# Row maxima of a global attention in pairs of 64-row matmuls, batched beside the value steps, with one pool of seven accumulator banks

## The chip, the cores and the metric

One Trainium2 chip, one of its cores. The metric is the device time of one execution in microseconds (us); lower is better. The engines are TensorE (PE, with its weight loads as PEld), VectorE (DVE), ScalarE (ACT), GpSimd (POOL) and SyncE (SP, which starts the transfers). Each runs its own queue of instructions in order, and they meet through semaphores. TensorE writes to eight accumulator banks of 128 partitions x 512 fp32 values, which VectorE and ScalarE read.

## The reference

The input is four images of 64 channels on 56 x 56 pixels, 3136 tokens each. Three blocks follow one another; the change touches the second.

```
h = window_attention(x)                      # shifted 4 x 4 windows, 8 heads
n = layernorm(h)                             # per token, 64 channels
q, k, v = n @ Wq.T, n @ Wk.T, n @ Wv.T       # one head of 64, all 3136 tokens of the image
energy = q @ k.T                             # 3136 x 3136 per image
att = softmax(energy, axis=-1) * 64 ** -0.5
h = h + att @ v
out = h + layernorm(experts(layernorm(h)) + layernorm(h)) * gamma + beta   # top 2 of 8 experts
```

The softmax needs, for each query, a number near the maximum of its row of energies, to be taken off before the exponential. Any number close to it serves, since the shift cancels in the division.

## The kernel before, in words

**Tiles and units.** The 3136 tokens of an image are held in 25 tiles of 128 (the last one half empty). Five tiles make a unit of 640 queries (`UT`, `UTOK`, halves `HF` of 320), five units an image (`UPB`), 20 units in all (`UNITS`).

**Window stage.** A pipeline of six stages over the units computes the window attention and the normalised tokens. Its last step stores each token twice in fp16, a high part in columns 0 to 62 and a low part in columns 64 to 126 of `xnu`, with a one in columns 63 and 127 (`split`, L1017; `scaled_tokens`, L1074). `tokens_turn` (L796) transposes the five tiles of a unit (L803) and ScalarE copies them to `xt` (L601). So `xt` holds, for each token, the high part in rows 0 to 63 and the low part in rows 64 to 127.

**Global stage.** Wq and Wk are multiplied into one 64 x 64 matrix, of which `a3` holds three parts. Per unit i the work consists of jobs and steps:

- Q (`q_proj`, L826; two halves): three matmuls of 320 columns; ScalarE copies the result to fp16 as `qh` (`q_high`, L632, L636) and VectorE stores the remainder as `ql` (`q_low`, L1154, L1157).
- M (`q_max`, L833, L839; 35 a unit): for one of the five query tiles and one of seven blocks of 448 keys (`KC`), one matmul of 128 rows x 128 queries x 448 keys, followed by a maximum over the keys on VectorE (`k_max`, L1159, L1163). `top` (L1171) reduces the seven numbers of each query and stores the negative in `zm`.
- T (`max_rows`, L841, L852; two halves): turns the negated maxima into rows; VectorE adds them to row 63 of `qh` (`q_shift`, L1165, L1169), against which the ones of `xt` stand.
- E (`energies`, L864, L874): for one of the 25 key tiles and each half of the queries, two matmuls of 320 columns (`qh` and `ql`). ScalarE takes the exponential into `p32` (L658), which has ten buffers.
- V (`values`, L877, L885): two fp32 matmuls per key tile, one for each half of the queries, each on 64 of the array's columns, accumulated in bank 4 over the 25 key tiles. An fp32 matmul shows as two records, so five V are 20 records.
- F (`finish`, L857, L861): after ScalarE has copied the sums out (`unnorm`, L638, L645), five fp32 matmuls with Wv; VectorE divides, adds to `h` (`close`, L1178, L1183 to L1189) and begins the layer norm of the third block (`close_norm`, L1191, in six stages; L1001, L1003 and so on). After the last unit of an image VectorE also sums its tokens (L1216).

**The order.** A table `jobs` (L306 to L328) fixes at which step g of 500 (20 units x 25 key tiles) each job stands; `LEAD` = 34 steps lie ahead of the first energies. Per step TensorE issues the energies of step g, then the jobs of g (mostly one or two M), and after every fifth step (`GROUP`) the five value steps of the group before (L889 to L897). VectorE and ScalarE walk the same table (L1194 and L647). M, Q, T and F share three banks (5, 6 and 7) in turn (`job_bank`, `JOBS`): a job waits until the third job before it has been read (`xslot`, L821). Energies use banks 0 to 3 in turn and wait for the exponential of four halves before (L871). No DMA runs in this stage except the loads of the expert weights at its start.

**After it** the expert stage runs: router, selection of the expert weights, and per unit two matmul layers. Its first layer (L973) also works on 64 rows of the array at a time: `xt3[0:64]` with one set of columns, `xt3[64:128]` with another, fp32. L932 and L944 are whole-array fp32 matmuls around it.

Of the kernel before, what the change touches and what calls it, by code (L numbers as in the profile page):

```python
# [24 lines left out]
UT = 5  # L25
# [10 lines left out]
KC = 448  # L36
NKC = NTOK // KC
# [46 lines left out]
def vit_tower(nc, x, wts, Wq, Wk, Wv, Wr, br, W1, b1_t, W2, fb2, gamma, beta, cst, out, tok):  # L84
    ctx = ExitStack()
    with ctx:
# [62 lines left out]
        CLOSE = TILES + GROUP + 2  # L149
        TAIL = 2  # L150
        LEAD = 34
        JOBS = 3
# [6 lines left out]
        mxk = [cut(UT * NKC).rearrange("p (t k) -> p t k", k=NKC) for _ in range(2)]  # L159
# [146 lines left out]
        jobs, njobs, maxima_jobs, shift_job, finish_job = {}, 0, {}, {}, {}  # L306
        for g in range(-LEAD, UNITS * TILES):
            jobs[g] = []
            for j in range(UNITS):
                k = g - TILES * j  # L310
                for n in range(UT * NKC):
                    if k == 2 - LEAD + n * TILES // (UT * NKC):
                        jobs[g].append(("M", j, n, njobs))
                        njobs += 1
                        maxima_jobs[j] = njobs
            for j in range(UNITS):
                k = g - TILES * j
                if k == CLOSE and j < UNITS - 1:
                    finish_job[j] = njobs
                    jobs[g].append(("F", j, 0, njobs))  # L320
                    njobs += 1
                for kind, first, step in (("T", shift_job, -3), ("Q", {}, -LEAD)):
                    if k == step:
                        first[j] = njobs
                        for hf in range(2):
                            jobs[g].append((kind, j, hf, njobs))
                            njobs += 1
        finish_job[UNITS - 1] = njobs  # L328
# [23 lines left out]
        def job_bank(idx):  # L352

            return bank[5 + idx % JOBS]
# [196 lines left out]
        def _(a):  # L551
# [80 lines left out]
            def q_high(i, hf, idx):  # L632
                if i >= 3 and hf == 0:
                    a.wait_ge(S["energies_ready"], 2 * TILES * (i - 2))
                a.wait_ge(S["job_computed"], idx + 1)
                a.activation(qh[i % 3][:, HF * hf:HF * hf + HF], job_bank(idx)[:, 0:HF], ACT.Copy).then_inc(S["query_high"], 1)  # L636

            def unnorm(i):  # L638

                a.wait_ge(S["step_added"], (i + 1) * TILES)  # L640
                if i >= 1:
                    a.wait_ge(S["job_computed"], finish_job[i - 1] + 1)
# [4 lines left out]
            for g in range(-LEAD, UNITS * TILES):  # L647
                for kind, i, n, idx in jobs[g]:
                    if kind == "Q":
                        q_high(i, n, idx)  # L650
                if g >= 0:
                    if g % TILES == GROUP and g > TILES:
                        unnorm(g // TILES - 1)
                    if g >= NP:
                        a.wait_ge(S["step_added"], g - NP + 1)
                    for hf in range(2):
                        a.wait_ge(S["energies_ready"], 2 * g + hf + 1)
                        a.activation(p32[g % NP][:, HF * hf:HF * hf + HF], bank[(2 * g + hf) % 4][:, 0:HF], ACT.Exp, scale=sc[:, 1:2]).then_inc(S["exp_ready"], 1)  # L658
# [42 lines left out]
        def _(t):  # L701
# [94 lines left out]
            def tokens_turn(u):  # L796
# [5 lines left out]
                for i in range(UT):  # L802
                    l = t.transpose(bank[2][:, :].bitcast(F16)[:, i * 128:i * 128 + 128], xnu[:, i, :], id16[:, :])  # L803
# [17 lines left out]
            def xslot(idx):  # L821
                if idx >= JOBS:
                    t.wait_ge(S["job_used"], idx - JOBS + 1)
                return job_bank(idx)

            def q_proj(i, hf, idx):  # L826
                bk_ = xslot(idx)
# [5 lines left out]
            def q_max(i, n, idx):  # L833
                tt, kc = n // NKC, n % NKC
                bk_ = xslot(idx)
                c0 = i // UPB * TILES * 128 + kc * KC
# [4 lines left out]
            def max_rows(i, hf, idx):  # L841

                t.wait_ge(S["maxima_ready"], i + 1)
                bk_ = xslot(idx)
# [12 lines left out]
            def finish(i, _, idx):  # L857
                t.wait_ge(S["sums_copied"], 2 * i + 2)
                bk_ = xslot(idx)
# [4 lines left out]
            def energies(i, k):  # L864
                s = i * TILES + k
                if k == 0:
                    t.wait_ge(S["job_used"], shift_job[i] + 2)
                kt = i // UPB * TILES + k
                for hf in range(2):
                    n = 2 * s + hf  # L870
                    if n >= 4:  # L871
                        t.wait_ge(S["exp_ready"], n - 3)
                    for j, q in enumerate((qh, ql)):
                        l = t.matmul(bank[n % 4][:, 0:HF], xt[:, kt * 128:kt * 128 + 128], q[i % 3][:, HF * hf:HF * hf + HF], start=j == 0, stop=j == 1)  # L874
                    l.then_inc(S["energies_ready"], 1)

            def values(s):  # L877

                i, k = s // TILES, s % TILES
# [8 lines left out]
            serve = {"Q": q_proj, "M": q_max, "T": max_rows, "F": finish}  # L888
# [479 lines left out]
```

## Time and profile before

| | |
|---|---|
| median of 3 runs | 1237.11 us (1235.6 to 1240.67) |
| the profiled execution | 1235.23 us |
| its span, first to last instruction | 1233.3 us |
| TensorE matmuls busy | 1103.2 us (89% of the span) |
| VectorE busy | 831.2 us (67%) |
| ScalarE busy | 706.3 us (57%) |
| GpSimd busy | 218.6 us (18%) |
| mean granted TensorE clock | 0.962 of full speed |

Times are in us unless marked ns. A matmul record lasts longer than its share of the array, since matmuls are pipelined; the distance from one start to the next is what it costs. The granted clock is a share of full speed: 1.00 is 2.4 GHz, and stretches at 1.2 GHz pull the mean down. The chain of waits is the chain of work that ended last, followed back from the last instruction to what released it.

### The profile page before, as it was taken

Reading aid. Unit: us, or ns where it says so; the run is one execution under the profiler, and the core shown is the slowest. Engines: PE = TensorE matmul, PEld = TensorE weight load, DVE = VectorE, ACT = ScalarE, POOL = GpSimd, SP = SyncE. Lnnn points to the kernel's source line nnn. Section 1 sums busy time; section 2 is a strip of 40 time slices with the busy share of each in tenths; the row PEclk is TensorE's granted clock in tenths of the full one; section 3 lists DMA queues with packets and bytes.
Section 4 is the critical chain, followed back from the end, with each engine's and each line's share of the span. In section 5 each row is a group of like instructions: output and inputs, shape, how many; then the busy total and the mean of one; then the engine's idle time right before and its main releaser. Section 6 shows DMA issues by size and latency. Waiting matters only on the chain.

```text
span 1233.3 us, 28433 instructions
## 1 busy us (share of the span) xinstructions
PE 1103.2 (89%) x11605; PEld 677.4 (55%) x11605; DVE 831.2 (67%) x1812; ACT 706.3 (57%) x1583; POOL 218.6 (18%) x258
## 2 busy tenths in 40 slices
PE   4777877749999999999999999999989999999992
PEld 3666656523555555555555555555545554468882
DVE  6688888869666666666676666666676663146785
ACT  3667777612666666656666656656656666535550
POOL 3343433310000000000000000000000000014776
PEclk9899999966999999999999999999999999999996
DMA  9440000010000000000000000000000000001223
GB/s 139 57 55 4 3 3 3 4 35 1 1 1 1 1 1 1 1 2 1 1 1 1 1 1 1 1 1 1 1 1 1 2 1 1 1 1 23 57 60 75
DMA packets 50555, 16.88 MB, mean 14 GB/s; under 512 B 46008, under 2 KB 50168, under 8 KB 50424
## 3 DMA queue, kind: packets, MB, share of 16 engines
q1 hardware_dynamic: 50210, 14.45, 7.4%
q8 instruction: 92, 1.51, 0.5%
q10 hardware_dynamic: 214, 0.60, 0.1%
q14 instruction: 39, 0.32, 0.1%
HBM read 11.76 MB, written 6.49 MB: 15 GB/s over the span
## 4 chain that ended last, share of the span: by engine, by line
PE 74%; DVE 11%; issue 7%; ACT 6%; POOL 1%; ACTq 0%; DVEq 0%; POOLq 0%
PE bank L885 23%; PE bank L874 20%; PE bank L839 10%; DVE scr L1163 3%; PE bank L741 3%; PE bank L932 2%; PE bank L944 2%; PE bank L776 2%; ACT scr L618 2%; PE bank L861 2%; PE bank L973 2%; PE bank L830 2%; PE bank L753 1%; PE bank L726 1%; PE bank L852 1%
## 5 line engine op out<-in xcount | busy, mean ns | idle before, releaser
L658 ACT ACTIVATE scr<-bank,sc 128x320 f32<-128x320 f32 x1000 | 444.3, 535 | 247.5 <-PE bank L874 246.6
L1163 DVE TENSOR_REDUCE scr<-bank 128x1 f32<-128x448 f32 x700 | 401.5, 618 | 229.7 <-PE bank L839 222.9
L874 PE MATMUL bank<-scr,xt 128*128 128x320 f16 x2000 | 362.4, 302 | 4.4 <-ACT scr L658 4.4
L885 PE MATMUL bank<-scr,xv 128*64 128x320 f32 x2000 | 291.0, 437 | 0.0
L874 PEld LDWEIGHTS bank<-scr,xt 128*128 128x128 f16 x2000 | 180.0, 99 | 164.2 <-issue 49.5
L839 PE MATMUL bank<-xt,scr 128*128 128x448 f16 x700 | 228.0, 367 | 4.6 <-DVE scr L1163 1.1
L885 PEld LDWEIGHTS bank<-scr,xv 128*64 128x64 f32 x2000 | 134.8, 136 | 129.6 <-ACT scr L658 22.3
L473 POOL TENSOR_TENSOR ln_s<-ln_s,nhalf 128x5 f32<-128x5 f32 x50 | 58.7, 1175 | 707.0 <-DVE ln_s L1005 683.2
L839 PEld LDWEIGHTS bank<-xt,scr 128*128 128x128 f16 x700 | 69.0, 99 | 62.5 <-DVE scr L1163 31.2
L618 ACT ACTIVATE scr<-bank 32x384 f32<-32x384 f32 x160 | 76.9, 481 | 35.9 <-PE bank L741 32.5
L1088 DVE TENSOR_SCALAR scr<-scr,cs 128x320 f32<-128x320 f32 x160 | 62.0, 416 | 9.0 <-ACT scr L589 8.8
L689 ACT ACTIVATE scr<-bank,scr 128x256 f32<-128x256 f32 x80 | 35.6, 528 | 52.6 <-PE bank L973 52.6
L741 PE MATMUL bank<-scr,cs 128*32 128x48 f32 x2560 | 37.1, 211 | 27.5 <-issue 27.5
L741 PEld LDWEIGHTS bank<-scr,cs 128*32 128x32 f32 x2560 | 33.2, 113 | 31.0 <-issue 30.2
L944 PEld LDWEIGHTS bank<-scr 128*128 128x128 f32 x400 | 47.1, 192 | 4.4 <-issue 3.3
L944 PE MATMUL bank<-scr 128*128 128x64 f32 x400 | 47.4, 274 | 0.0
L645 ACT ACTIVATE scr<-bank 64x320 f32<-64x320 f32 x40 | 17.2, 431 | 45.9 <-PE bank L885 45.4
L511 POOL TENSOR_TENSOR h<-h,ber 128x320 f32<-128x320 f32 x20 | 17.3, 863 | 147.1 <-DVE xw L1011 147.1
L636 ACT ACTIVATE scr<-bank 128x320 f16<-128x320 f32 x40 | 17.4, 437 | 42.0 <-PE bank L830 41.8
L753 PE MATMUL bank<-scr 128*32 128x128 f32 x800 | 29.2, 284 | 13.3 <-issue 10.4
L1044 DVE TENSOR_TENSOR scr<-bank,bias 128x512 f32<-128x512 f32 (+1 forms) x40 | 17.8, 486 | 30.2 <-PE bank L753 30.2
L460 POOL TENSOR_TENSOR scr<-scr 128x640 f32<-128x640 f32 x20 | 25.6, 1279 | 69.8 <-DVE scr L1065 69.7
(173 smaller groups left out, 1148.5 us busy)
## 6 DMA issues: line engine op xcount, KB each, us to landing
scr<-in_x SPq DMA_DIRECT2D x6, 756.0 KB, 7.7
tokens<-scr SPq DMA_DIRECT2D x20, 160.0 KB, 2.1
out<-tokens SPq DMA_DIRECT2D x55, 56.0 KB
scr<-in_x SPq DMA_DIRECT2D x2, 476.0 KB, 7.7
scr<-in_W SPq DMA_DIRECT2D x3, 256.0 KB, 4.6
scr<-in_x SPq DMA_DIRECT2D x2, 280.0 KB, 7.3
cs<-in_cst ACTq DMA_DIRECT2D x1, 530.0 KB, 5.4
wt<-in_wts SPq DMA_DIRECT2D x1, 361.0 KB, 5.1
```

The costliest lines, as they stand in the source:

```text
L473: g.tensor_tensor(y, var, nhalf[:, :], ALU.pow).then_inc(S["root_ready"], 1)
L618: a.activation(vb[u % 2][r, 24 * i:24 * i + 24, 16 * q:16 * q + 16], bank[3 + i][r, 0:384].rearrange("p (n c) -> p n c", c=16), ACT.Copy). ...
L658: a.activation(p32[g % NP][:, HF * hf:HF * hf + HF], bank[(2 * g + hf) % 4][:, 0:HF], ACT.Exp, scale=sc[:, 1:2]).then_inc(S["exp_ready"], 1)
L689: a.activation(hs[u % 2][k][:, c0:c0 + w], bank[2 + n][:, 0:w], ACT.Gelu, bias=b1s[:, bk_:bk_ + 1])\
L741: l = t.matmul(bank[3 + j // 4][32 * q:32 * q + 32, j % 4 * 96:j % 4 * 96 + 96].rearrange("p (n c) -> p n c", c=16)[:, :, 8 * par:8 * par ...
L753: l = t.matmul(bank[5 + tt // 4][32 * q:32 * q + 32, tt % 4 * 128:tt % 4 * 128 + 128], qb[u % 2][:, p, :], km[:, p, :, :], start=True, sto ...
L839: t.matmul(bk_[:, 0:KC], qh[i % 3][:, tt * 128:tt * 128 + 128], xt[:, c0:c0 + KC], start=True, stop=True).then_inc(S["job_computed"], 1)
L874: l = t.matmul(bank[n % 4][:, 0:HF], xt[:, kt * 128:kt * 128 + 128], q[i % 3][:, HF * hf:HF * hf + HF], start=j == 0, stop=j == 1)
L885: l = t.matmul(bank[4][64 * hf:64 * hf + 64, 0:HF], xv[:, kt, :], p32[s % NP][:, HF * hf:HF * hf + HF], start=k == 0, stop=k == TILES - 1)
L944: l = t.matmul(bank[6 + u % 2][:, C * i:C * i + C], hs[u % 2][k][:, hidden_at(i):hidden_at(i) + 128], w2s[:, 2 * (u // UPB) + k, :], start ...
L1088: v.tensor_scalar(km[:, :, hh, :], halves(kk), cs[:, C_HEAD + hh:C_HEAD + hh + 1], None, ALU.mult).then_inc(S["key_head_masked"], 1)
L1163: v.tensor_reduce(mxk[i % 2][:, n // NKC, n % NKC:n % NKC + 1], job_bank(idx)[:, 0:KC], AX.X, ALU.max).then_inc(S["job_used"], 1)
```

## The change

The table `jobs` is replaced by one written order, `global_work`, that TensorE, ScalarE and VectorE all walk:

- Unit 0's Q, its maxima, unit 1's Q and unit 0's T come first. Then 100 groups follow, five per unit. A group is five E, then Q or T where due, one pair of maxima, F (in the first group of a unit, for the unit before), the five V of the same group, and two more pairs of maxima (three in the first seven groups).
- A maximum is now taken over the high parts alone, with 64 rows of the array. Key tiles 0 to 11 of an image are stored as before, with the high part in rows 0 to 63; tiles 12 to 24 are turned upside down, with the high part in rows 64 to 127 (two transposes of 64 columns each in place of one of 128). A pair of matmuls takes 512 keys of tiles 0 to 11 on the rows 0 to 63 and 512 keys of tiles 12 to 23 on the rows 64 to 127, into two banks. 15 pairs make a unit, and L (`q_max_rest`), five matmuls of 64 columns into one bank, covers the last 64 keys. VectorE reduces each bank of a pair for itself, so 30 reduces of 512 and one of 5 x 64 stand in place of 35 of 448.
- Banks 0 to 3 and 5 to 7 are one pool. Which bank each output takes is fixed when the program is written: `bank_order` walks the order with a cost table and takes the bank that would come free first. TensorE waits for the last reader of that bank (`freed`).
- VectorE's norm stages stand in the second group of a unit, behind the first pair; the last of them in the third group; the image sums in the fourth group.

The core of the diff:

```diff
-KC = 448
-NKC = NTOK // KC
+KC = 512
+NKC = 3
+UPRIGHT = 12
+REST = NTOK - 128 * UPRIGHT - KC * NKC
...
+        def global_order():
+            queue = [(i, n) for i in range(1, UNITS) for n in range(PAIRS)]
+            per_group = [4 if g < 7 else 3 for g in range(UNITS * GROUPS)]
...
+            work = [("Q", 0, 0), ("Q", 0, 1)] + [("M", 0, n) for n in range(PAIRS)] + [("L", 0, 0)]
+            work += [("Q", 1, 0), ("Q", 1, 1), ("T", 0, 0), ("T", 0, 1)]
+            for g in range(UNITS * GROUPS):
+                j, r = divmod(g, GROUPS)
+                work += [("E", j, GROUP * r + k) for k in range(GROUP)]
+                for i in range(2, UNITS):
+                    if first[i] == g + 1:
+                        work += [("Q", i, 0), ("Q", i, 1)]
+                if r == GROUPS - 1 and j + 1 < UNITS:
+                    work += [("T", j + 1, 0), ("T", j + 1, 1)]
+                work += pairs(1)
+                if r == 0 and j >= 1:
+                    work += [("F", j - 1, 0)]
+                work += [("V", j, GROUP * r + k) for k in range(GROUP)]
+                work += pairs(per_group[g] - 1)
+            return work + [("F", UNITS - 1, 0)]
...
+        WRITE_NS = {"E": 272, "M": 108, "L": 160, "Q": 410, "T": 350, "F": 550}
+        READ_NS = {"E": 425, "M": 607, "L": 420, "Q": 900, "T": 450, "F": 1400}
+        def bank_order():
+            free = {k: 0 for k in (0, 1, 2, 3, 5, 6, 7)}
+            pe, reader, choice = 0, {"exp": 0, "max": 0}, {}
+            for kind, i, n in global_work:
+                if kind == "V":
+                    pe += 526
+                for part in range(WRITES[kind]):
+                    k = min(free, key=lambda z: (free[z], z))
...
+                    who = "exp" if kind == "E" else "max"
+                    pe = max(pe, free[k]) + WRITE_NS[kind]
+                    reader[who] = max(reader[who], pe + 250) + READ_NS[kind]
+                    free[k] = reader[who] + 130
...
@@ tokens_turn
-                    l = t.transpose(bank[2][:, :].bitcast(F16)[:, i * 128:i * 128 + 128], xnu[:, i, :], id16[:, :])
+                    if u % UPB * UT + i < UPRIGHT:
+                        l = t.transpose(dst, xnu[:, i, :], id16[:, :])
+                    else:
+                        t.transpose(dst[0:64], xnu[:, i, 64:128], id16[:, :])
+                        l = t.transpose(dst[64:128], xnu[:, i, 0:64], id16[:, :])
@@ TensorE
+            def freed(kind, i, n, part=0):
+                k = bank_of[kind, i, n, part]
+                if last_exp.get(k):
+                    t.wait_ge(S["exp_ready"], last_exp[k])
+                if last_use.get(k):
+                    t.wait_ge(S["job_used"], last_use[k])
...
-                t.matmul(bk_[:, 0:KC], qh[i % 3][:, tt * 128:tt * 128 + 128], xt[:, c0:c0 + KC], start=True, stop=True).then_inc(S["job_computed"], 1)
+                pair = [freed("M", i, n, side) for side in range(2)]
+                for side in range(2):
+                    r = slice(64 * side, 64 * side + 64)
+                    c0 = (i // UPB * TILES + UPRIGHT * side) * 128 + kc * KC
+                    t.matmul(pair[side][:, 0:KC], qh[i % 3][r, tt * 128:tt * 128 + 128], xt[r, c0:c0 + KC], start=True, stop=True).then_inc(S["job_computed"], 1)
...
+            def q_max_rest(i):
+                bk_ = freed("L", i, 0)
+                c0 = (i // UPB * TILES + UPRIGHT) * 128 + NKC * KC
+                for tt in range(UT):
+                    l = t.matmul(bk_[:, REST * tt:REST * tt + REST], qh[i % 3][64:128, tt * 128:tt * 128 + 128], xt[64:128, c0:c0 + REST], start=True, stop=True)
+                l.then_inc(S["job_computed"], 1)
@@ VectorE
+                elif kind == "L":
+                    k_max_rest(i)
+                    top(i)
...
+                elif kind == "V" and i >= 1:
+                    r, k = divmod(n, GROUP)
+                    if r == 1:
+                        close_norm(i - 1, k)
+                    elif (r, k) == (2, GROUP - 1):
+                        close_norm(i - 1, NORM - 1)
+                    elif (r, k) == (3, GROUP - 1) and i % UPB == 0:
+                        image_sums(i // UPB - 1)
```

The columns 63 and 127 of `xnu` are now both written for the half-empty last tile, so that empty keys have zero there in either place.

## Rows read from the trace of the kernel before

**Rows 1.** Windows: stretch, length, PE PEld DVE ACT POOL busy, granted clock, DMA, GB/s

```profile
270.00:298.80 28.80, 26.53 (x66) 6.75 (x67) 25.91 (x52) 1.75 (x4) 0.00 (x0) 0.56 0.21 37
298.80:1071.00 772.20, 756.72 (x5072) 412.04 (x5072) 493.26 (x985) 473.98 (x1074) 38.81 (x38) 0.99 0.00 1
```

**Rows 2.** Chain of waits, 299 to 1071 us, by engine and line

```profile
by line: PE bank L885 36.2%; PE bank L874 32.5%; PE bank L839 13.9%; DVE scr L1163 4.2%; PE bank L861 2.6%; issue 2.5%; PE bank L830 2.1%; ACT scr L658 1.3%; PE bank L852 1.2%; DVE ln_q L1001 1.1%; DVE ln_s L1003 1.1%; DVE acc L1216 1.1%; D
```

**Rows 3.** Chain of waits in order of time: start, us, what

```profile
484.46 0.53 PE bank L852 x8
...
486.79 2.84 PE bank L885 x20
489.63 0.65 PE bank L874 x4
...
490.66 0.54 PE bank L874 x4
491.20 0.19 PE bank L839
...
499.21 1.06 PE bank L861 x10
...
514.00 0.91 PE bank L830 x6
```

**Rows 4.** Groups by line and shape, 299 to 1071: count, busy us, mean ns, idle before

```profile
L658 ACT ACTIVATE scr<-bank,sc 128x320 f32<-128x320 f32 x1000 | 444.3, 535 | 247.5 <-PE bank L874 246.6
L1163 DVE TENSOR_REDUCE scr<-bank 128x1 f32<-128x448 f32 x658 | 378.9, 618 | 229.6 <-PE bank L839 222.9
...
L839 PE MATMUL bank<-xt,scr 128*128 128x448 f16 x655 | 205.5, 356 | 2.6
...
L1216 DVE TENSOR_REDUCE acc<-xw 128x64 f32<-128x1600 f32 x3 | 8.5, 2835 | 0.0
```

**Rows 5.** Timeline of TensorE in the last stage: 64-row halves, then whole-array matmuls

```profile
1153.23 1.56 PE L973 MATMUL bank<-scr 64*128 64x256 f32 x8
1154.72 1.99 PE L932 MATMUL bank<-scr 128*128 128x256 f32 x8
```

**Rows 6.** Timeline of TensorE around the value steps of one group

```profile
486.44 0.35 PE L839 MATMUL bank<-xt,scr 128*128 128x448 f16 x1
486.72 2.91 PE L885 MATMUL bank<-scr,xv 128*64 128x320 f32 x20
489.56 0.72 PE L874 MATMUL bank<-scr,xt 128*128 128x320 f16 x4
```

**Rows 7.** Timeline of the weight loads beside one energy step

```profile
490.31 0.56 PEld L874 LDWEIGHTS bank<-scr,xt 128*128 128x128 f16 x4
...
491.64 0.10 PEld L839 LDWEIGHTS bank<-xt,scr 128*128 128x128 f16 x1
```

**Rows 8.** Timeline: one group's exponentials; VectorE's chained maxima in the lead

```profile
490.11 4.37 ACT L658 ACTIVATE scr<-bank,sc 128x320 f32<-128x320 f32 x10 [2.74 <-PE bank L874]
...
273.00 18.15 DVE L1163 TENSOR_REDUCE scr<-bank 128x1 f32<-128x448 f32 x34
```

**Rows 9.** Timeline of TensorE: a shift that stands behind the image sums

```profile
523.10 0.33 PE L852 MATMUL bank<-id,scr 128*64 128x128 f16 x3
526.27 0.32 PE L852 MATMUL bank<-id,scr 128*64 128x64 f16 x5 [2.84 <-DVE scr L1163]
```

**Rows 10.** Timeline of TensorE: a group near the end, without maxima

```profile
1060.16 3.66 PE L874 MATMUL bank<-scr,xt 128*128 128x320 f16 x20
1063.75 2.91 PE L885 MATMUL bank<-scr,xv 128*64 128x320 f32 x20
```

**Rows 11.** Timeline of TensorE: from the first shift to the first energies

```profile
296.55 0.98 PE L852 MATMUL bank<-id,scr 128*64 128x128 f16 x8
...
298.79 0.47 PE L874 MATMUL bank<-scr,xt 128*128 128x320 f16 x1
```

**Rows 12.** Timeline of TensorE in the window stage: one unit's transposes

```profile
151.22 0.44 PE L803 MATMUL bank<-id,scr 128*128 128x128 f16 x5
```

More of the change, by code:

```diff
@@ L148, in vit_tower @@
         NP = 2 * GROUP
[L149 to L152, printed above, removed]
+        GROUPS = TILES // GROUP
         p32 = [cut(UTOK) for _ in range(NP)]
@@ L158, in vit_tower @@
         rd = cut(UT)
-        mxk = [cut(UT * NKC).rearrange("p (t k) -> p t k", k=NKC) for _ in range(2)]
+        mxk = [cut(UT * (2 * NKC + 1)).rearrange("p (t k) -> p t k", k=2 * NKC + 1) for _ in range(2)]
         mq = cut(UT)
@@ L302, in unit_tiles @@
             return slice(u * UT, u * UT + UT)
[L306 to L327, printed above, removed]
@@ L328, in vit_tower, with pairs @@
-        finish_job[UNITS - 1] = njobs
+        PAIRS = UT * NKC
+        def global_order():
+            queue = [(i, n) for i in range(1, UNITS) for n in range(PAIRS)]
+            per_group = [4 if g < 7 else 3 for g in range(UNITS * GROUPS)]
+            first = {}
+            at_ = 0
+            for g, n in enumerate(per_group):
+                for i, k in queue[at_:at_ + n]:
+                    first.setdefault(i, g)
+                at_ += n
+            def pairs(n):
+                got = []
+                for _ in range(min(n, len(queue))):
+                    i, k = queue.pop(0)
+                    got.append(("M", i, k))
+                    if k == PAIRS - 1:
+                        got.append(("L", i, 0))
+                return got
+            work = [("Q", 0, 0), ("Q", 0, 1)] + [("M", 0, n) for n in range(PAIRS)] + [("L", 0, 0)]
[14 more added lines that the diff above has]
+            return work + [("F", UNITS - 1, 0)]
@@ L330, in vit_tower @@
+        bank_of = bank_order()
+        job_of, njobs = {}, 0
+        for kind, i, n in global_work:
+            for part in range(0 if kind == "E" else WRITES[kind]):
+                job_of[kind, i, n, part] = njobs
+                njobs += 1
         STAGES = 6
@@ L645, in unnorm, with exponentials @@
                     a.activation(un[r, HF * hf:HF * hf + HF], bank[4][r, 0:HF], ACT.Copy).then_inc(S["sums_copied"], 1)
[L647 to L658, printed above, removed]
+            def exponentials(i, k):
+                g = i * TILES + k
+                if k == 0 and i >= 1:
+                    unnorm(i - 1)
+                if g >= NP:
+                    a.wait_ge(S["step_added"], g - NP + 1)
+                for hf in range(2):
+                    a.wait_ge(S["energies_ready"], 2 * g + hf + 1)
+                    a.activation(p32[g % NP][:, HF * hf:HF * hf + HF], out_bank("E", i, k, hf)[:, 0:HF], ACT.Exp, scale=sc[:, 1:2]).then_inc(S["exp_ready"], 1)
+            for kind, i, n in global_work:
+                if kind == "Q":
+                    q_high(i, n)
+                elif kind == "E":
+                    exponentials(i, n)
             unnorm(UNITS - 1)
@@ L886, in values @@
                 l.then_inc(S["step_added"], 1)
-            serve = {"Q": q_proj, "M": q_max, "T": max_rows, "F": finish}
-            for g in range(-LEAD, UNITS * TILES + GROUP):
-                if 0 <= g < UNITS * TILES:
-                    energies(g // TILES, g % TILES)
-                for kind, i, n, idx in jobs.get(g, ()):
-                    serve[kind](i, n, idx)
-                if g >= GROUP and g % GROUP == GROUP - 1:
-                    for s in range(g - 2 * GROUP + 1, g - GROUP + 1):
-                        values(s)
-            finish(UNITS - 1, 0, finish_job[UNITS - 1])
+            for kind, i, n in global_work:
+                if kind == "E":
+                    energies(i, n)
+                elif kind == "V":
+                    values(i, n)
+                elif kind == "M":
+                    q_max(i, n)
+                elif kind == "L":
+                    q_max_rest(i)
+                elif kind == "Q":
+                    q_proj(i, n)
+                elif kind == "T":
+                    max_rows(i, n)
+                else:
+                    finish(i)
             def keep_warm(bk_, n):
```

130 lines of the change are left out of this document (64 added, 66 removed).

## The prediction

> **What bounds the kernel now.** I first split the run by stage with the windows view [rows 1]. The stage that the change rewrites runs from 298.8 to 1071 us: 772.2 us of the profiled 1233.3, with TensorE busy for 756.7 of them at a granted clock of 0.99, VectorE for 493 and ScalarE for 474. Before it lies a lead of 28.8 us, in which the maxima of the first unit are taken; there the clock is 0.56. The chain of waits over the stage [rows 2] runs almost wholly on TensorE: value steps (L885), energies (L874) and maxima (L839) are 82.6% of it, VectorE's maximum reduce only 4.2%. So in this stage a microsecond taken from TensorE is a microsecond of time, while one taken from VectorE or ScalarE buys little.
>
> Pieces of that chain in order of time give prices [rows 3]: one energy step (four 320-column matmuls) 0.54, the first after value steps 0.65; one 448-column maximum 0.19; five value steps 2.84; a pair of query projections 0.91; a shift (T) 0.53; a finish (F) 1.06. Maxima in the stage: 655 [rows 4]. Sum: energies 500 x 0.543 + 100 x 0.11 = 282.5; values 100 x 2.84 = 284; maxima 655 x 0.189 = 123.8; 18 query pairs 16.4; 19 shifts at 0.64 (with the same 0.11 behind them) 12.2; 19 finishes 20.1. That is 739, so 33 us are stalls: some 4 at the cold start, 3 x 2.84 where a shift waits behind VectorE's image sums, and small bank waits.
>
> **The change, part by part.**
>
> *Maxima.* A maximum matmul now contracts 64 rows instead of 128, and two run as a pair on the two halves of the rows, 512 columns each. 35 matmuls per unit become 15 pairs and five 64-column rests. A 512-column matmul alone should take 0.54/4 x 512/320 = 0.217 us [rows 3]. Whether two halves run side by side is seen in the last stage, where L973 is also 64 rows x 128 in two halves, in fp32 [rows 5]: eight records (256 and 384 columns by turns) take 1.56 us from first start to last end. The 256-column ones of L932, whole array, eight records in 1.99, are spaced (1.99 - 0.16)/8 = 0.23, where 0.16 is the tail that a record has beyond its stream (0.35 for a maximum spaced 0.19 [rows 6, 3]); one after the other, eight of L973 would take 4 x 0.23 + 4 x 0.345 = 2.3, side by side 4 x 0.345 = 1.4. With the tail, 1.56 is side by side. Bounds for a pair are 0.217 and 0.434; I take 0.23, near the lower end, since L973 shows next to no loss. The rests: per matmul between 0.066 (T's eight in 0.53) and 0.106 (F's ten in 1.06), so 0.33 to 0.53 a unit; 0.4. In the stage stand 19 units: 285 x 0.23 + 19 x 0.4 = 73 in place of 123.8.
>
> What the weights cost is weighed here. In this trace four whole-array loads occupy 0.56 us [rows 7] and lie beside four matmuls that are spaced 0.136, so loads for the same rows cost nothing. The Trainium skill, "TensorE: Matmul & The Clock Gate", Part 3, The mechanism, says that weight loads overlap running matmuls only when their row groups differ, though it also mentions a background weight buffer. By that rule the load of each following pair would stand open; by the rows it is hidden, and I go by the rows. The rule's case is a rival below.
>
> *Changes of shape.* A maximum pair uses the array as 64 x 128, values as 128 x 64, energies as 128 x 128. In the trace a change shows as a gap: a maximum that starts at 486.44 is followed by values at 486.72, 0.28 later where 0.19 is usual [rows 6], and energies behind values cost 0.11 more [rows 3]: 0.1 a change. L973 follows and precedes whole-array matmuls with no larger gap. A group has had two changes (into the values and out). With maxima on both sides of the values it has four: E, M, V, M, E. Groups with maxima are 93 (28 pairs in the first seven groups, then three a group); a finish adds one in 18 of them, a shift saves one in 19: 186 + 18 - 19 = 185 changes, 18.5 us. Bounds: 0.09 and 0.15 each, 17 to 28 us.
>
> *Banks and the order.* Energies get a pool of seven banks instead of four, shared with the maxima, and values follow the exponentials of their own group instead of the group before. I worked one steady group, zero at its first energy matmul. ScalarE starts 0.55 later (489.56 to 490.11 [rows 6, 8]) and does ten exponentials in 4.37 us, each 0.535 long [rows 4, 8], so spaced (4.37 - 0.535)/9 = 0.426: they end at 1.08, 1.51, 1.93, 2.36, 2.78 ... 4.91. VectorE's chained reduces of 448 are spaced (18.15 - 0.618)/33 = 0.53 [rows 4, 8]; for 512 I scale to 0.60, 0.685 long. The two pairs ahead of the energies hold four banks; the reduces start at about -0.2 and free them at 0.49, 1.08, 1.68 and 2.28. Three banks are free at zero. So the ten halves find banks at 0, 0, 0, 0.49, 1.08, 1.08, 1.51, 1.68, 1.93, 2.28, and TensorE, at 0.27 a half, asks at 0, 0.27, 0.54, 0.81, 1.08, 1.35, 1.62, 1.89, 2.16, 2.43: none waits. The pair behind needs banks freed at 2.36 and 2.78 and is due at 2.8. Values start near 3.2; the last step, at 5.5, needs the exponential of 4.91. The group closes on TensorE near 6.5, and ScalarE has 1.6 us of idle in which the copies of Q and of the value sums go. So the order works, but with hardly any slack where energies meet the burst: I book 0.15 us a group, 14 us, for the fixed bank choice being off; bounds 0 and 0.4 (37 us).
>
> What VectorE queues behind a wait: the low query part waits for ScalarE's copy behind all ten exponentials, so in that group the first pair's reduces begin near 6.3 and end at 7.5, when the burst's begin anyway. The norm stages and, three times, the image sums (2.84 [rows 4]) now stand between the first pair's reduces (3.3 to 4.5) and the burst (from 7); the shift that stood 2.84 us behind the sums (TensorE rows at 523.10 and 526.27 [rows 9]) no longer does, worth up to 8.5 us. VectorE's work per unit stays near 493/20 = 25 us [rows 1] (30 reduces at 0.60 for 35 at 0.53), so it is not the bound at 36 us a unit. No DMA of the stage moves; POOL's roots and beta additions keep their place behind VectorE's norm stages.
>
> *Groups without maxima.* Six groups at the end have none today; there energies take 3.59 us (1060.16 to 1063.75), paced by four banks [rows 10]. Seven banks give 2.8. These few microseconds are within the stalls.
>
> *Lead.* Ten of unit 1's maxima leave it. TensorE's shift stands at 296.55 and the first energies at 298.79, with maxima between [rows 11]. 30 reduces of 0.60 and a rest replace 35 of 0.53, so unit 0 is done as late as now; gone are about ten reduces less what hid beside the copies: 4 us, bounds 2 and 5.
>
> *Window stage.* 13 of 25 tiles are turned by two transposes instead of one, 52 more in all. Five take 0.44 us today [rows 12], 0.06 each when chained; with changes of shape 0.1 each is 5 us of TensorE work, mostly beside other work: +1, bounds 0 and 5.
>
> *Sum.* 739 - 123.8 + 73.1 + 18.5 = 706.8, stalls 4 + 14 = 18: 725 for the stage, 47 less than 772. With -4 and +1: 50 less. The profiled execution took 1235.23 us, 1.9 below the median, so 1235.2 - 50.3 = 1184.9 there and **1187** against the median.
>
> **Rivals.**
> 1. *The burst starves the energies* (slower). If the four banks of the burst come back later than worked out (a reduce of 512 longer, or the fixed choice naming a bank that VectorE still holds), energies have at most four banks. The place is the start of every group; the price is known from the groups that run on four banks now, 3.59 against 2.83: 0.76 x 93 = 71 us, so 1258. It decides when the burst's reduces end over 0.3 us late. For it: zero slack at the fifth half, and values have lost their one-group delay, so nothing makes the time up. Against: VectorE is idle a third of the stage.
> 2. *The halves don't run side by side* (the change doesn't do what it says): a pair costs 0.434, 285 x 0.2 = 58 us more, 1245. Against it stands L973.
> 3. *Loads of the next pair stand open*: 0.1 on each of 285 pairs (a load record is about 0.1 [rows 7]), 28 us, 1215. This is what the Trainium skill's rule on row groups, cited above, would do here.
> 4. *Stalls vanish* and the sums' 8.5 us come free: 1167.
>
> **How the numbers follow.** My forecast with its own bounds (1170 to 1205) has 0.71. Rival 3, or stalls of 0.4 a group: 0.14. Rival 1: 0.06. Rival 2: 0.05. Rival 4: 0.04. The range 1170 to 1220 leaves out rivals 1, 2 and 4. Within 0.5% (6 us, about what a measurement can tell) falls half of rival 2 and a part-way rival 1: 0.05. Slower: 0.07. Faster: 0.88.
>
> **What would show it.** Right: the stage lasts about 725 us; L839's successor shows two 512-column records per pair that start within hundredths of each other, next pair 0.23 on; five energies still take about 2.8 from first to first value step less the pair; ScalarE idles 1 to 2 us per group. Wrong: TensorE waits on VectorE's reduce between energies (rival 1), starts of a pair 0.2 apart (rival 2), pairs 0.33 apart (rival 3), or a chain that moves to ScalarE.

## The result, and the profile after

The changed kernel takes 1222.6 us (median of 4 runs, 1217.65 to 1223.96) beside 1236.36 for the kernel before on the same chip: ratio 0.9885, 95% interval 0.9858 to 0.9912. It is faster, as forecast, but by 14 us (1.2%) where 50 had been forecast, and outside the range of 1170 to 1220.

The windows view of the changed kernel, cut at its first maximum (264.8), its first energy (286.1) and its last value step (1063.3); columns as in [rows 1]:

```profile
0.00:264.80 264.80, 184.61 (x5601) 149.32 (x5601) 210.23 (x540) 168.41 (x344) 97.68 (x138) 0.93 0.24 32
264.80:286.10 21.30, 11.65 (x49) 3.46 (x49) 20.95 (x38) 0.88 (x2) 0.00 (x0) 0.50 0.23 40
286.10:1063.30 777.20, 733.19 (x5115) 379.58 (x5115) 486.07 (x916) 463.28 (x1074) 38.84 (x38) 0.97 0.00 1
1063.30:1220.80 157.50, 130.10 (x892) 105.71 (x892) 102.11 (x238) 62.67 (x163) 82.61 (x82) 0.92 0.19 42
```

The same four stretches of the kernel before are 272.4, 26.4, 777.1 and 157.4 us long. So the lead gave 5.1 us (forecast: 4), the stretch before it was 7.6 shorter in this execution, and the stage that the change was about, where 47 were expected, gave nothing: 777.2 for 777.1. Yet TensorE has 28 us less to do in it (733 busy for 761). The gain was made and lost inside the stage.

Where it was lost shows when the starts of the value steps are listed group by group. In the kernel before a unit takes 38.7 us, again and again. In the changed kernel:

```
first value step to first value step of the next group, us, in units 6 to 9 of 0 to 19
unit    group 1-2   2-3     3-4     4-5     5-1     sum
6       7.42        8.70    7.01    7.43    7.92    38.48
7       7.43       10.10    7.38    7.43    7.92    40.26
8       7.43        9.52    7.77    7.43    7.92    40.07
9       7.43        8.69    7.01    7.44    7.92    38.49
```

A group without Q, T or F was worked out at 6.5 us. Four of the five steps are near that (group 1-2 holds a Q of 0.9, 4-5 a T of 0.5, 5-1 an F of 1.2). The step from the second to the third group is 2.1 us longer than 6.59, what such a step takes where nothing crowds it (`e1` below), in units 6 and 9; in units 7 and 8 it is 3.5 and 2.9 longer, and the step behind it is longer too.

The timeline of TensorE of the changed kernel over one such step, in unit 5 (L941 energies, L891 Q, L902 maxima, L952 values):

```profile
494.81 2.38 PE L941 MATMUL bank<-scr,xt 128*128 128x320 f16 x16
497.03 0.98 PE L891 MATMUL bank<-xt,a 128*128 128x320 f16 x6
497.98 0.39 PE L902 MATMUL bank<-xt,scr 64*128 64x512 f16 x2
498.31 2.91 PE L952 MATMUL bank<-scr,xv 128*64 128x320 f32 x20
501.15 0.60 PE L902 MATMUL bank<-xt,scr 64*128 64x512 f16 x4
501.69 0.99 PE L941 MATMUL bank<-scr,xt 128*128 128x320 f16 x6
504.57 2.98 PE L941 MATMUL bank<-scr,xt 128*128 128x320 f16 x14 [1.89 <-DVE scr L1236]
507.48 0.61 PE L902 MATMUL bank<-xt,scr 64*128 64x512 f16 x2
508.02 3.46 PE L952 MATMUL bank<-scr,xv 128*64 128x320 f32 x20
```

Up to 501.69 all goes as in the worked group, and the burst (the two pairs behind the values) takes 0.54 to the first energy. Then the energies get three halves out (six matmuls) and stop until 504.57, released by VectorE's maximum reduce (L1236). TensorE stands still for 1.89 us. The 14 energies after that take 2.98 and the values 3.46 in place of 2.91, and this has another cause, as the same place in unit 6 shows, where the wait is just as long (timeline of TensorE):

```profile
545.04 2.18 PE L941 MATMUL bank<-scr,xt 128*128 128x320 f16 x14 [1.89 <-DVE scr L1236]
...
547.48 2.91 PE L952 MATMUL bank<-scr,xv 128*64 128x320 f32 x20
```

The windows view of 3.3 us in each, first unit 5, then unit 6, gives the granted clock (last but two):

```profile
505.80:509.10 3.30, 3.30 (x13) 1.33 (x14) 1.48 (x3) 2.31 (x6) 0.00 (x0) 0.50 0.00 0
546.30:549.60 3.30, 3.30 (x25) 1.74 (x26) 2.17 (x4) 2.27 (x6) 0.25 (x1) 1.00 0.00 0
```

So the crowded step loses time twice. TensorE waits 1.88 to 1.97 us in each of the units 1 to 17. In 11 of these 17 the granted clock falls soon after to 0.50, which is 1.2 GHz, for 3.4 us; in unit 5 that is 3 us after TensorE stopped. Why six are spared, the trace does not say. A unit without this (4, 6, 9, 11, 13) lasts 38.48 to 38.49 us, one with it 40.0 to 40.3; where the image sums stand in it, 38.90 without and 40.5 with it. That is 1.5 to 1.8 each time, some 17 us in all.

The chain of waits of the changed kernel over the same stretch says what VectorE was doing (start, us, what):

```profile
497.69 1.41 ACT scr L701 x3
499.10 0.34 ACT scr L681
499.43 0.02 issue
499.46 0.89 DVE scr L1229 x2
500.34 1.19 DVE scr L1236 x2
501.54 0.41 DVE ln_s L1068
...
502.17 0.50 DVE ln_c L1071
...
502.70 0.50 DVE ln_q L1073
...
503.23 0.50 DVE ln_s L1075
...
503.75 0.17 DVE ln_s L1077
503.92 0.60 DVE scr L1236
504.52 0.05 issue
504.57 2.98 PE bank L941 x14
```

Read from the top: the last exponentials, ScalarE's copy of Q (L681), VectorE's low part of Q (L1229), only then the reduces of the pair that had been ready since 498.4, then the layer norm but for its last stage (L1068 to L1077), and at 503.92 the first reduce of the burst, ready since 501.5. It ends 2.3 us later than without the two things ahead of it, and the energies wait for its bank.

### The profile page after: what moved, and what is told of

Its sections match the earlier page's. It is cut to its first block, busy times and chain, and to the rows that moved or that the text cites. A ratio compares the mean times of both kernels' runs of the same rounds, so it can differ in the third digit from the quotient of the medians.

```text
span 1220.8 us, 28664 instructions
## 1 busy us (share of the span) xinstructions
PE 1059.5 (87%) x11657; PEld 638.1 (52%) x11657; DVE 819.4 (67%) x1732; ACT 695.2 (57%) x1583; POOL 219.1 (18%) x258
## 4 chain that ended last, share of the span: by engine, by line
PE 58%; DVE 15%; ACT 15%; issue 8%; SPq 1%; POOL 1%; DMA 1%; ACTq 0%; POOLq 0%; DVEq 0%
PE bank L952 19%; PE bank L941 17%; ACT scr L701 8%; PE bank L902 6%; DVE scr L1236 5%; ACT scr L663 3%; PE bank L1004 2%; PE bank L790 2%; PE bank L1016 2%; PE bank L931 2%; PE bank L825 2%; PE bank L1045 2%; DVE scr L1229 1%; ACT scr L626 1%; SPq L426 1%
## 5 line engine op out<-in xcount | busy, mean ns | idle before, releaser
L701 ACT ACTIVATE scr<-bank,sc 128x320 f32<-128x320 f32 x1000 | 435.1, 546 | 275.1 <-PE bank L941 272.5
L1236 DVE TENSOR_REDUCE scr<-bank 128x1 f32<-128x512 f32 x600 | 377.3, 683 | 187.1 <-PE bank L902 186.4
L941 PE MATMUL bank<-scr,xt 128*128 128x320 f16 x2000 | 315.8, 309 | 38.9 <-DVE scr L1236 35.2
L952 PE MATMUL bank<-scr,xv 128*64 128x320 f32 x2000 | 295.4, 442 | 0.0
L941 PEld LDWEIGHTS bank<-scr,xt 128*128 128x128 f16 x2000 | 177.3, 100 | 180.6 <-DVE scr L1236 64.3
L952 PEld LDWEIGHTS bank<-scr,xv 128*64 128x64 f32 x2000 | 136.4, 138 | 124.4 <-ACT scr L701 18.2
L902 PE MATMUL bank<-xt,scr 64*128 64x512 f16 x600 | 107.4, 399 | 12.5 <-DVE scr L1236 6.4
L902 PEld LDWEIGHTS bank<-xt,scr 64*128 64x128 f16 x600 | 26.4, 94 | 90.0 <-issue 58.8
L1229 DVE TENSOR_TENSOR scr<-bank,scr 128x320 f16<-128x320 f32 x40 | 17.9, 486 | 50.0 <-ACT scr L681 50.0
L775 PE MATMUL bank<-wt,xw 128*128 128x128 f32 (+1 forms) x120 | 23.2, 316 | 14.8 <-DVE scr L1101 12.2
L825 PE MATMUL bank<-scr 128*32 128x64 f32 x1600 | 30.2, 231 | 6.2 <-ACT scr L626 6.1
```

The lines of the kernel that those rows point to most:

```text
L701: a.activation(p32[g % NP][:, HF * hf:HF * hf + HF], out_bank("E", i, k, hf)[:, 0:HF], ACT.Exp, scale=sc[:, 1:2]).then_inc(S["exp_ready"], 1)
L825: l = t.matmul(bank[0][32 * q:32 * q + 32, tt * C:tt * C + C], pts[:, p, WT * w:WT * w + 2 * WT], vb[u % 2][:, w0 + w, :], start=w == 0, s ...
L902: t.matmul(pair[side][:, 0:KC], qh[i % 3][r, tt * 128:tt * 128 + 128], xt[r, c0:c0 + KC], start=True, stop=True).then_inc(S["job_computed" ...
L941: l = t.matmul(bk_[:, 0:HF], xt[:, kt * 128:kt * 128 + 128], q[i % 3][:, HF * hf:HF * hf + HF], start=j == 0, stop=j == 1)
L952: l = t.matmul(bank[4][64 * hf:64 * hf + 64, 0:HF], xv[:, kt, :], p32[s % NP][:, HF * hf:HF * hf + HF], start=k == 0, stop=k == TILES - 1)
L1236: v.tensor_reduce(mxk[i % 2][:, n // NKC, k:k + 1], out_bank("M", i, n, side)[:, 0:KC], AX.X, ALU.max).then_inc(S["job_used"], 1)
```

## The experiments

Two theories were set against each other. A: one group in five is crowded, because the wait for Q's copies and the norm stages fall on VectorE in the same group. B: the burst and the values of the own group lose time everywhere. All ratios are to the kernel before on the same chip.

**Norm stages one group later** (`e1`).

```diff
-                    if r == 1:
+                    if r == 2:
                         close_norm(i - 1, k)
-                    elif (r, k) == (2, GROUP - 1):
+                    elif (r, k) == (3, GROUP - 1):
                         close_norm(i - 1, NORM - 1)
-                    elif (r, k) == (3, GROUP - 1) and i % UPB == 0:
+                    elif (r, k) == (4, GROUP - 1) and i % UPB == 0:
```

> VectorE's norm stages move from the second group of a unit to the third, the last stage to the fourth, the image sums to the fifth; nothing else changes. Theory A (one crowded group: in the second group VectorE first waits for ScalarE's query copies and then runs the norm stages, so the burst's reduces start some 2 us late and the next energies starve): the step from the second to the third value group falls from 8.7 to 10.2 us to about 7.1, the others stay; 18 units x 2.5 us = 45 us less than the changed kernel, about 1178 us. Theory B (the burst and the values of the own group lose time in every group, and the crowded one only shows it most): the delay moves with the norm stages, under 10 us gained, about 1215 us.

Measured: 1182.5 us, ratio 0.956 (0.953 to 0.9589), 40 us less than the changed kernel. The steps of a unit are now 7.43, 6.59, 7.40, 7.43 and 7.92, in all 36.77, alike in the units 2 to 17 but for the three with the image sums, whose last step is 8.80. Theory A holds, B falls: nothing but VectorE's order was touched. Its windows view over the stage, with 44.5 us less than the changed kernel's 777.2:

```profile
288.10:1020.80 732.70, 716.35 (x5115) 375.05 (x5115) 486.33 (x916) 460.24 (x1075) 38.81 (x38) 1.00 0.00 1
```

The units 1 to 17 alone, first in the changed kernel, then in `e1`:

```profile
331.33:1005.12 673.79, 631.20 (x4409) 325.95 (x4408) 439.08 (x827) 394.78 (x918) 34.76 (x34) 0.97 0.00 1
333.49:962.77 629.28, 614.40 (x4409) 321.29 (x4408) 439.36 (x827) 391.60 (x918) 34.73 (x34) 1.00 0.00 1
```

All of the 44.5 us are in them. The clock is at 1.00 throughout in `e1`, so some 17 of the 44.5 are the stretches at 0.50, gone with the wait that they followed; the other 27 are the wait itself, less what the jobs cost in their new places. No run changes the clock alone, but none of the kernels below that has no such wait (`e2`, `e4`, `e6`, `e7`, `e8`) shows a stretch at 0.50 in these units.

**Q at the end of its group** (`e2`).

```diff
-                for i in range(2, UNITS):
-                    if first[i] == g + 1:
-                        work += [("Q", i, 0), ("Q", i, 1)]
                 if r == GROUPS - 1 and j + 1 < UNITS:
...
                 work += pairs(per_group[g] - 1)
+                for i in range(2, UNITS):
+                    if first[i] == g + 1:
+                        work += [("Q", i, 0), ("Q", i, 1)]
```

> The query projection (Q) moves from in front of a group's first maximum pair to the end of the group, behind the burst; the norm stages stay in the second group. VectorE then no longer waits for ScalarE's ten exponentials and copies before it reduces the first pair. Theory A: the second group has then only the norm stages in it, which fit; about 7.1 to 7.5 us from the second to the third value group, 35 to 45 us less than the changed kernel, 1178 to 1188 us. Theory B: the same loss from the norm stages alone, under 10 us gained.

Measured: 1182.68 us, ratio 0.9568 (0.9533 to 0.9603). Taking the other of the two things out of the crowded group gives the same 40 us, clock included. Neither alone is the cause; their meeting is. The steps are 6.59, 7.93 (with the Q of 0.9 in it), 7.01, 7.43 and 7.92: norm stages and a burst fit in one group, with 0.4 us of delay.

**Whole-array maxima** (`e3`).

```diff
-                    r = slice(64 * side, 64 * side + 64)
+                    r = slice(0, 128)
```

> Each maximum matmul contracts 128 rows again (high and low parts), so the two of a pair run one after the other on the whole array; count, banks, order and reads by VectorE stay as in the changed kernel. If a pair side by side costs 0.22 and one after the other 0.43, a group with three pairs grows by 0.6 us less two changes of shape of 0.1: 0.4 us in groups where TensorE has no slack (four of five), 0.4 x 75 = 30 us more than the changed kernel, about 1252 us. If the pairing is worth nothing in time because the stalls decide everywhere (theory B), within 10 us of the changed kernel.

Measured: 1245.16 us, ratio 1.0064 (1.0045 to 1.0082), 22.6 more than the changed kernel. The timeline of TensorE in this kernel, a burst with the energies behind it, and a single pair with the values behind it:

```profile
537.76 1.04 PE L902 MATMUL bank<-xt,scr 128*128 128x512 f16 x4
538.63 2.92 PE L941 MATMUL bank<-scr,xt 128*128 128x320 f16 x20
...
550.58 0.59 PE L902 MATMUL bank<-xt,scr 128*128 128x512 f16 x2
551.10 1.30 PE L952 MATMUL bank<-scr,xv 128*64 128x320 f32 x8
```

Two pairs to the first energy take 0.87, so 0.435 each; with halves side by side it was 501.15 to 501.69, 0.54 with one change of shape in it. A single pair to the first value step takes 0.52 here and 0.33 (497.98 to 498.31) there. The pairing is therefore worth 0.33 + 0.19 = 0.52 us in a group of three pairs, changes of shape already paid, 48 us over 93 groups. Only half shows in the time, for two reasons. The clock stays at 1.00 in the units 1 to 17 of this kernel, so it does not pay the changed kernel's 17 us:

```profile
339.84:1027.88 688.04, 656.53 (x4408) 348.87 (x4407) 439.13 (x827) 391.78 (x918) 34.73 (x34) 1.00 0.00 1
```

And its crowded step is not longer by 0.52 but shorter, 8.60 in all but the first for 8.70 at full clock: TensorE's wait there is 1.35 us in place of 1.89. That is some 0.6 in each of 17, 10 us. 48 less 17 and 10 is 21, near the 22.6 measured. The banks named are the same in both kernels; why the wait is shorter was not followed up.

**The bank walk told of VectorE's other work** (`e4`).

```diff
...
                 if kind == "V":
                     pe += 526
+                    if i >= 1 and n // GROUP == 1:
+                        reader["max"] = max(reader["max"], pe) + 460
+                if kind == "M" and last_kind == "Q":
+                    reader["max"] = max(reader["max"], reader["exp"] + 2 * 425 + 900)
+                last_kind = kind
```

> Only the fixed choice of banks changes: its cost walk now books the norm stages (0.46 us each) and the wait for the query copies on VectorE, so energies behind the crowded group should be given banks that exponentials free, not banks of the burst. VectorE's work and order stay. If the fixed choice names held banks while others lie free, the second group's step falls by about 1 us of its 2 to 3 lost: 15 to 20 us less than the changed kernel, about 1205 us. If VectorE's lateness alone decides, within 6 us of the changed kernel.

Measured: 1195.08 us, ratio 0.9656 (0.9621 to 0.969), 27.5 less than the changed kernel, more than expected. In the timeline of TensorE of this kernel the energies behind the crowded group run through, at the pace of the exponentials:

```profile
498.79 0.61 PE L907 MATMUL bank<-xt,scr 64*128 64x512 f16 x4
499.33 4.08 PE L946 MATMUL bank<-scr,xt 128*128 128x320 f16 x20
503.47 0.39 PE L907 MATMUL bank<-xt,scr 64*128 64x512 f16 x2
```

while VectorE reaches the burst no sooner than before, 2.7 us after its first pair starts where it was 2.8 (its timeline in the same kernel):

```profile
501.39 0.17 DVE L1082 TENSOR_SCALAR ln_s<-ln_s 128x5 f32<-128x5 f32 x1
501.47 3.70 DVE L1241 TENSOR_REDUCE scr<-bank 128x1 f32<-128x512 f32 x6
```

So some 27 of the 40 us were not the lateness itself. The choice of banks, fixed when the program is written, had given the fourth half a bank of the burst, while three exponentials had already freed theirs (in the changed kernel by 503.6, 0.9 before the wait ended). TensorE's queue is in order, so it stood there. The units 1 to 17 in this kernel:

```profile
335.87:979.13 643.26, 627.87 (x4409) 315.58 (x4408) 438.16 (x827) 390.58 (x918) 34.77 (x34) 1.00 0.00 1
```

They are 30.5 us shorter than in the changed kernel. The crowded step, 7.84 for 8.70 at full clock, accounts for 14 of them, 16 times 0.86 (in unit 1 it is 9.29); the other 17 or so are the clock, which no longer falls. That second part is why the gain is larger than expected.

**The window stage's part alone** (`e5`): the kernel before with the turned tiles.

```diff
...
+                    if u % UPB * UT + i < 12:
+                        l = t.transpose(dst, xnu[:, i, :], id16[:, :])
+                    else:
+                        t.transpose(dst[0:64], xnu[:, i, 64:128], id16[:, :])
+                        l = t.transpose(dst[64:128], xnu[:, i, 0:64], id16[:, :])
...
```

> The kernel before with one part of the change alone: tiles 12 to 24 turned upside down by two transposes each (and the ones in both columns); global stage as before, with whole-array maxima, which come out the same for turned tiles. In the profiled execution of the changed kernel the first maximum stood 7.6 us earlier than before, where +1 had been forecast. If the split transposes cause that, about 1229 us and a first maximum near 265 us; if the window stage only varies from one execution to the next, within 3 us of the kernel before.

Measured: 1231.22 us, ratio 0.998 (0.9955 to 1.0004). No difference that can be told. The start of the first maximum was 262.4 in this profile, 264.8 in the changed kernel's, and from 266.9 to 270.7 in those of the other kernels with the same window stage; 7.6 us between two single executions say little.

**Norm stages spread over three groups** (`e6`): three in the third group, two in the fourth, the last at the start of the fifth; the image sums at the end of the fifth.

```diff
-                    if r == 1:
+                    if r == 2 and k < 3:
                         close_norm(i - 1, k)
-                    elif (r, k) == (2, GROUP - 1):
+                    elif r == 3 and k < 2:
+                        close_norm(i - 1, 3 + k)
+                    elif (r, k) == (4, 0):
                         close_norm(i - 1, NORM - 1)
-                    elif (r, k) == (3, GROUP - 1) and i % UPB == 0:
+                    elif (r, k) == (4, GROUP - 1) and i % UPB == 0:
```

> As the kernel with the norm stages in the third group, but spread: three stages in the third group, two in the fourth, the last at the start of the fifth. There the third group's step stayed 7.40 against 6.59 us for a free one, since five norm stages still push the burst's reduces some 0.8 us back. Theory A: with at most 1.2 us of norm work between pair and burst the step falls to 6.6, 0.8 x 18 = 14 us less than with the norms together, about 1168 us. Theory B (no slack anywhere): the delay spreads with the stages, within 5 us of 1182.

Measured: 1176.2 us, ratio 0.9516 (0.9492 to 0.9539): the lowest median of all, though its interval meets that of `e1`. The third step fell from 7.40 to 7.08, not to 6.6. In the three units with the image sums the last step rose from the 8.80 of `e1` to 9.53, which gives 2 us back. The timeline of VectorE in this kernel shows what stands in the burst there:

```profile
499.11 1.29 DVE L1236 TENSOR_REDUCE scr<-bank 128x1 f32<-128x512 f32 x2 [0.31 <-PE bank L902]
500.31 0.48 DVE L1240 TENSOR_REDUCE scr<-bank 128x5 f32<-128x320 f32 x1
500.83 0.19 DVE L1253 TENSOR_REDUCE scr<-scr 128x5 f32<-128x35 f32 x1
501.06 0.18 DVE L1254 TENSOR_SCALAR scr<-scr 128x5 f16<-128x5 f32 x1
501.13 1.29 DVE L1236 TENSOR_REDUCE scr<-bank 128x1 f32<-128x512 f32 x2
```

The rest (L1240) and its unit's final maximum come between the two pairs of the burst.

**The rest behind the burst** (`e8`): as `e6`, with L after both pairs.

```diff
-                    if k == PAIRS - 1:
-                        got.append(("L", i, 0))
+                got += [("L", i, 0) for kind, i, k in got if k == PAIRS - 1]
```

> The spread kernel with one more move: the rest (L) and the reduces behind it stand behind both pairs of the burst, not between them. In the spread kernel the third group's step is 7.08 against 6.59, and VectorE does 0.85 us of rest work between the two pairs' reduces, which holds the second pair's banks. If that is the 0.49, the step falls to about 6.7 (the rest still takes TensorE 0.1): 0.4 x 18 = 7 us less, about 1169 us. If the norm stages in front of the burst are what is left, the step stays at 7.1 and the time within 3 us of 1176.

Measured: 1180.92 us, ratio 0.9547 (0.9515 to 0.9579). The third step went from 7.08 to 6.98 only, so the place of the rest is a tenth of a microsecond; its own cost on TensorE, 500.83 to 501.07 in that kernel, is 0.24. The remaining 0.15 is not accounted for. In the time, `e8` can't be told from `e6` or `e1`.

**A finer bank walk** (`e7`): as `e6`, with the norm stages, the wait for Q (as in `e4`), 0.09 us for each change of shape and 549 ns for a value step in the walk.

```diff
...
+                shape = "R" if kind in "ML" else "C" if kind in "VT" else "W"
+                if shape != last_shape:
+                    pe += 90
+                last_shape = shape
                 if kind == "V":
-                    pe += 526
+                    pe += 549
+                    if i >= 1 and (n // GROUP == 2 and n % GROUP < 3 or n // GROUP == 3 and n % GROUP < 2 or n == 4 * GROUP):
+                        reader["max"] = max(reader["max"], pe) + 510
...
```

> The spread norm stages and a cost walk for the banks that knows them, the wait for the query copies and the changes of shape (0.09 us each). Order and work as in the spread kernel. If what is left of stalls (a shift's pair waits 0.38 for a bank; three steps 0.9 behind the image sums) is the fixed choice, 0.3 x 19 + 3 x 0.5 = 7 us less than the spread kernel, about 1161 us; if the banks are really all held, within 3 us of it.

Measured: 1179.74 us, ratio 0.9545 (0.9519 to 0.9572): no gain. One step became longer (6.84 for 6.59), the shift's stayed at 7.43. This finer walk does not help; that another choice of banks would not, it does not show.

## Why the prediction was wrong, step by step

**The step that failed** is the one on what VectorE queues behind a wait. It priced two things in turn, and each price was about right: Q's wait moves the first pair's reduces to 6.3 to 7.5 us of its group, "when the burst's begin anyway"; the norm stages stand between the first pair's reduces "(3.3 to 4.5)" and the burst. The second sentence took the undelayed times of the first pair. But both stand in the same group. The diff says so: with 28 pairs in the first seven groups and three in each later one, unit 4's first pair falls in group 12 (counted from 0), so its Q in group 11, the second of unit 2. In the same way the Q of every unit from 3 to 19 falls in the second group of the units 1 to 17, and the norm stages stand in the second group too. Put together, by the prediction's own numbers, the norm work would have begun at 7.5 and the burst's reduces near 10 instead of 7. `e1` and `e2` each undo the meeting from one side and each give back 40 us.

**A fall of the clock behind a wait** was put at nothing. The sum prices every matmul of the stage at the rates of the kernel before, whose clock there was 0.99, and a wait at its own length. In the changed kernel 11 of the 17 waits were followed by a stretch at 0.50, some 17 us, about half of the 35.6 by which 1187 was missed. The kernel before had shown it, in two of its three shifts behind the image sums: the step of unit 5, with a wait of 2.84 and the clock at 1.00 behind it, lasts 10.51 us, those of units 10 and 15, with as long a wait and a stretch at 0.50, 11.86 and 11.97.

**The fixed choice of banks** was booked at 0.15 us in every group, 14 us. In groups that go to plan it cost nothing (6.59 in `e1`, for 6.5 worked out). In the crowded one it turned a delay that costs about 13 us (1195 to 1182) into one of 40, of which some 17 are the clock's.

**Rival 1** named this mechanism, the burst's banks coming back late, with its point of decision, 0.3 us. It was given 0.06 and priced as a thing of every group. It happened in one of five, at 2.1 us in place of 0.76, and up to 3.6 with the clock. Rival 4's 1167 does not come out of its terms: the sums' 8.5 us are gone from the forecast already, and 1187 less its 18 us of stalls is 1169.

**Right, with their measured sizes:**

- The pair: 0.23 forecast. A burst of two takes 0.54 to the first energy, one change of 0.1 in it: 0.22 each. Both records of a pair lie within 0.39 us, and one alone is 0.39 long, so they start together. Rival 2 falls. That `e3`, where they run one after the other, measured 1245.16 beside this rival's 1245 is luck: `e3` also has the waits of the crowded group, which the rival's sum does not hold, and fewer changes of shape.
- The loads of the next pair: hidden. With 0.1 open, the burst would take 0.64. The second pair's weights go to the same two row groups, as those of the energies in [rows 7]. The Trainium skill, "TensorE: Matmul & The Clock Gate", Part 3, The mechanism, has a sentence by which loads overlap running matmuls only where the row groups differ. The trace, with 0.54, does not agree with that sentence. The same section names loads into a background weight buffer as another case, which no run here tells apart. Rival 3 falls.
- Changes of shape: 0.1 each; single pair to values 0.33, of which 0.22 is the pair.
- The free group: 6.5 worked out, 6.59 in `e1`. The groups at the end without maxima: 5.64 by the forecast's rates, 5.67 measured, 6.43 before [rows 10].
- The stage in `e1`, 44.4 us shorter than the 777.1 of the kernel before: 47 were forecast. With the two jobs apart the whole comes to 1182.5, against a forecast of 1187; that is a kernel other than the one forecast, and bears out the sum of the terms, not each of them.
- The image sums: the shift behind them no longer stands still [rows 9]; the group is 0.4 longer three times where it was 2.8 longer, and 4.2 and 4.3 where the clock fell.
- The lead: 5.1 for 4, just over its bound of 5.

**Mis-sized, small:** the shift (T) was given no wait. Its pair finds its banks 0.38 us late in 14 of 18 units, 5 us (changed kernel, timeline of TensorE):

```profile
481.77 0.49 PE L922 MATMUL bank<-id,scr 128*64 128x128 f16 x8
482.63 0.39 PE L902 MATMUL bank<-xt,scr 64*128 64x512 f16 x2 [0.38 <-ACT scr L701]
```

**Open.** Of the 14 us that the changed kernel gained, 5.1 are the lead's. The stage gave none in the profiled execution. What the rest is, the window stage or its spread from one execution to the next, is not settled: `e5` allows a gain of up to 5.6 us (0.45% of 1236) and allows none.

## What to carry to other kernels

When jobs are moved in a fixed order, write down for one period which of them fall in the same group on each engine, from the counts in the code, before pricing them one at a time: two delays that each fit in an engine's idle time need not fit together. Where outputs take their banks from a plan made in advance, the plan is only as good as the work it knows of; a queue in order waits for the named bank while others lie free, and that wait can cost more than the delay which caused it. A wait of TensorE can also cost more than its length, here 1.5 to 1.8 us of lower clock in 11 of 17 cases: before a long step is put down to dependencies alone, the granted clock is read for that step by itself, since the mean over the stage (0.97) hardly shows it. A total that hardly moves although the busy time of the limiting engine fell is read by listing the periods: here four of five were as worked out.

## What the runs showed that was not expected

That moving three lines of VectorE's order, with no work taken away, is worth 40 us of 1222.6, and that two thirds of it (27.5 us) could be had without moving anything, by naming other banks. That 11 of the 17 waits were followed by 3.4 us at a granted clock of 0.50 was not expected either. The rest was as the rows of the kernel before had shown: halves of the array side by side in fp16 as in fp32, 0.22 us for a pair of 512 columns, and 0.1 us for a change of shape.
